# Attention by four heads and 256 queries instead of two heads and 512, with the work beside it in four column tiles

### Which function is being tuned?

```python
# one layer, per sequence: x is [2048, 1024], 16 heads of 64
x = x + attn(layernorm(x))        # qkv = x @ Wqkv + bqkv; causal softmax(q k^T / 8) v; out @ Wproj + bproj
h = layernorm(x)
x = x + (h @ W.T + b) + (h @ V_r) @ C.T      # rank 32
```

### Which lines change?

A batch of attention now has four heads (`q`, two pairs) and 256 queries. A step computes the scores of four heads by 256 queries (still two row tiles of 64), one exponential of 128 x 4 x 256, and, on the diagonal, one mask of 128 x 4 x 128. PV writes 32 output rows for each of four heads in four column tiles: two groups of four matmuls for the two halves of a head's 64 values, and one group of four for the denominators, which stand once for 32 rows. The exact causal area of the scores is the same. The chains beside attention run as four matmuls of 32 columns, the transposes beside it as four of 32 columns for each block, the fold likewise with the low-rank operands padded by zeros to 128 rows. Rows of the attention's output lie in another order, so `Wproj` is loaded in 8 pieces by that order and the V bias in another order. The accumulators' copies `o_sb` and `r_sb` have two buffers. Only the last 2 row tiles of the output projection, not 4, come after attention. The rest of the edits below are left out; they rename indices.

```diff
@@ beside
-    w.unit("Q", 0, 0)
-    w.unit("K", 0, 0)
+    for p in range(2):
+        w.unit("Q", 0, p)
+        w.unit("K", 0, p)
...
-                w.side("LWP")
+                w.side("LWP", 0)
...
             w.unit("WE", dc, oh)
+            if 0 < 2 * dc + oh < KC:
+                w.side("LWP", 2 * dc + oh)
...
-    n = T - 4
+    n = T - 2
@@ schedule
-    batches = [(g, p, b) for g in range(G) for p in range(NP) for b in range(2 * g + 2)]
+    B = T // 2
+    batches = [(g, q, b) for g in range(B) for q in range(NQ) for b in range(g + 1)]
...
+    opens = {w.end_of["P", t, 0] - 2 + half: place[t // 2, NQ - 1, t // 2] + 3 for t in range(T - 2) for half in range(2)}
...
-        while at < mid and (w.items[at][0] <= 2 * credit or j == len(batches) - 1):
+        while at < mid and opens.get(at, 0) <= j and (w.items[at][0] <= 2 * credit or j == len(batches) - 1):
@@ build_nc
-        p_sb = E(nc.sbuf_tensor("p_sb", [128, P_BUFS, 2, 512], BF16))
+        p_sb = E(nc.sbuf_tensor("p_sb", [128, P_BUFS, 4, 256], BF16))
...
-        pv_o = E(nc.psum_tensor("pv_o", [128, 512], F32))
-        pv_d = E(nc.psum_tensor("pv_d", [128, 512], F32))
+        pv_o = E(nc.psum_tensor("pv_o", [128, 2, 256], F32))
+        pv_d = E(nc.psum_tensor("pv_d", [128, 256], F32))
@@ pool_program
-                    e.tensor_tensor(part, part, tri01[:].unsqueeze(1).broadcast_to((128, 2, 128)), ALU.mult).then_inc(s_mask, 1)
+                    e.tensor_tensor(part, part, tri01[:].unsqueeze(1).broadcast_to((128, 4, 128)), ALU.mult).then_inc(s_mask, 1)
@@ tensor_program, chain
-                        for c in (0, 64):
-                            i = e.matmul(bank(n)[c:c + 64, :], lhsT(kc)[:, c:c + 64], rhs(kc), start=(kc == 0),
+                        for c in range(0, 128, 32):
+                            i = e.matmul(bank(n)[c:c + 32, :], lhsT(kc)[:, c:c + 32], rhs(kc), start=(kc == 0),
                                          stop=(kc == KC - 1), tile_position=(0, c), skip_group_check=True)
...
+            def turn(n, t):
+
+                for col in range(0, D, 128):
+                    if n_head <= n < n_mid:
+                        for c in range(0, 128, 32):
+                            i = e.transpose(bank_bf(n)[c:c + 32, col:col + 128], xn_of(t)[:, col + c:col + c + 32], id_b[:],
+                                            tile_position=(0, c))
+                    else:
+                        i = e.transpose(bank_bf(n)[:, col:col + 128], xn_of(t)[:, col:col + 128], id_b[:])
+                return i
@@ tensor_program, WE
-                        e.matmul(bank(n), vrT[:, dc * 128:(dc + 1) * 128], cT[:, oh * 512:(oh + 1) * 512], start=True, stop=False)
+                        for c in range(0, 128, 32):
+                            e.matmul(bank(n)[c:c + 32, :], vrT[:, dc * 128 + c:dc * 128 + c + 32], cT[:, oh * 512:(oh + 1) * 512],
+                                     start=True, stop=False, tile_position=(0, c), skip_group_check=True)
                         for j in range(4):
-                            i = e.matmul(bank(n)[:, j * 128:(j + 1) * 128], w_st[:, 4 * oh + j, dc * 128:(dc + 1) * 128], id_b[:],
-                                         start=False, stop=(j == 3))
+                            for c in range(0, 128, 32):
+                                i = e.matmul(bank(n)[c:c + 32, j * 128:(j + 1) * 128],
+                                             w_st[:, 4 * oh + j, dc * 128 + c:dc * 128 + c + 32], id_b[:],
+                                             start=False, stop=(j == 3), tile_position=(0, c), skip_group_check=True)
@@ tensor_program, S and PV
-                    for hd in range(2):
-                        i = e.matmul(sc[:, n % 2, hd, off:512], k_fm[64 * hd:64 * hd + 64, p, ki * 128:(ki + 1) * 128],
-                                     qa[64 * hd:64 * hd + 64, p, g * 512 + off:(g + 1) * 512], start=True, stop=True,
-                                     tile_position=(64 * hd, 0), skip_group_check=True)
+                    for pp in range(2):
+                        for hd in range(2):
+                            i = e.matmul(sc[:, n % 2, hd, 256 * pp + off:256 * pp + 256],
+                                         k_fm[64 * hd:64 * hd + 64, 2 * q + pp, ki * 128:(ki + 1) * 128],
+                                         qa[64 * hd:64 * hd + 64, 2 * q + pp, g * 256 + off:(g + 1) * 256], start=True, stop=True,
+                                         tile_position=(64 * hd, 0), skip_group_check=True)
...
-                    for hd in range(2):
-                        e.matmul(pv_o[64 * hd:64 * hd + 64, off:512], v_sb[:, ki, (2 * p + hd) * 64:(2 * p + hd + 1) * 64],
-                                 p_sb[:, n % P_BUFS, hd, off:512], start=(ki == 0), stop=(ki == 4 * g + 3),
-                                 tile_position=(0, 64 * hd), skip_group_check=True)
-                    for hd in range(2):
-                        i = e.matmul(pv_d[64 * hd:64 * hd + 64, off:512], ones[:],
-                                     p_sb[:, n % P_BUFS, hd, off:512], start=(ki == 0), stop=(ki == 4 * g + 3),
-                                     tile_position=(0, 64 * hd), skip_group_check=True)
+                    for d in range(2):
+                        for h in range(4):
+                            e.matmul(pv_o[32 * h:32 * h + 32, d, off:256], v_sb[:, ki, 256 * q + 64 * h + 32 * d:256 * q + 64 * h + 32 * d + 32],
+                                     p_sb[:, n % P_BUFS, 2 * (h % 2) + h // 2, off:256], start=(ki == 0 and d == 0),
+                                     stop=(ki == 2 * g + 1), tile_position=(0, 32 * h), skip_group_check=True)
+                    if ki == 0 and m > 0:
+                        pe.wait_ge(s_ld, m)
+                    for h in range(4):
+                        i = e.matmul(pv_d[32 * h:32 * h + 32, off:256], ones[:],
+                                     p_sb[:, n % P_BUFS, 2 * (h % 2) + h // 2, off:256], start=(ki == 0), stop=(ki == 2 * g + 1),
+                                     tile_position=(0, 32 * h), skip_group_check=True)
@@ scalar_program
-                    e.activation(p_sb[:, n % P_BUFS, :, off:512], sc[:, n % 2, :, off:512], AF.Exp, bias=0.0, scale=0.125).then_inc(s_exp, 1)
+                    e.activation(p_sb[:, n % P_BUFS, :, off:256],
+                                 sc[:, n % 2, :, :].rearrange("p b (h c) -> p (b h) c", h=2)[:, :, off:256], AF.Exp, bias=0.0, scale=0.125).then_inc(s_exp, 1)
```

More of the change, by code:

```diff
@@ L17 @@
 NP = H // 2
+NQ = H // 4
 DMA16 = 16
@@ L76, in ln_a, with ln_s, ln_r @@
         w.side("ST", t)
+        w.side("RS", t)
+    def ln_s(t):
+        w.side("ST", t)
+    def ln_r(t):
         w.side("RS", t)
@@ L126, in beside @@
     w.side("LD", 9)
-    for p in range(1, NP):
+    for p in range(2, NP):
         w.unit("Q", 0, p)
@@ L143, in beside @@
             if nxt < T and k % each == 0:
-                ln_a(nxt + k // each)
+                ln_s(nxt + k // each)
             if nxt < T and k % each == 1:
+                ln_r(nxt + k // each)
+            if nxt < T and k % each == 2:
                 ln_b(nxt + k // each)
@@ L171, in stats @@
             w.side("XB", i + 3, 1)
-        ln_a(T + i)
+        ln_s(T + i)
     def norm(i):
@@ L191, in beside @@
     w.unit("P", 1, 0)
+    ln_r(T)
     norm(0)
@@ L195, in beside @@
     w.unit("HT", 0)
+    ln_r(T + 1)
     for i in range(2, n):
@@ L201, in beside @@
         ffn(i - 2, 0)
+        ln_r(T + i)
         w.unit("HT", i - 1)
         ffn(i - 2, 1)
+    norm(n - 1)
+    mid = len(w.items)
     ffn(n - 2, 0)
-    norm(n - 1)
+    w.unit("HT", n - 1)
     ffn(n - 2, 1)
[L207 to L210, removed]
     w.unit("P", n, 0)
@@ L213, in beside @@
     stats(n)
+    ln_r(T + n)
     w.unit("P", n + 1, 0)
+    norm(n)
     w.unit("P", n + 1, 1)
-    norm(n)
     stats(n + 1)
-    w.unit("P", n + 2, 0)
+    ln_r(T + n + 1)
+    ffn(n - 1, 0)
     w.unit("HT", n)
-    w.unit("P", n + 2, 1)
     norm(n + 1)
-    stats(n + 2)
-    w.unit("P", n + 3, 0)
+    ffn(n - 1, 1)
+    ffn(n, 0)
     w.unit("HT", n + 1)
[L225 to L229, removed]
     ffn(n, 1)
-    norm(n + 3)
     ffn(n + 1, 0)
-    w.unit("HT", n + 3)
     ffn(n + 1, 1)
-    for i in (n + 2, n + 3):
-        ffn(i, 0)
-        ffn(i, 1)
     return w, head, mid
@@ L244, in schedule @@
     units = w.numbered()
-    batches = [(g, p, b) for g in range(G) for p in range(NP) for b in range(2 * g + 2)]
+    B = T // 2
+    batches = [(g, q, b) for g in range(B) for q in range(NQ) for b in range(g + 1)]
     place = {x: j for j, x in enumerate(batches)}
-    weight = [sum(0.1 + 0.23 * (4 - max(0, ki - 4 * g)) + (0.3 if ki >= 4 * g else 0.0) for ki in (2 * b, 2 * b + 1))
-              for g, p, b in batches]
-    weight = [x + (0.5 if b == 1 else 0.0) for x, (g, p, b) in zip(weight, batches)]
+    weight = [sum(0.1 + 0.46 * (2 - max(0, ki - 2 * g)) + (0.3 if ki >= 2 * g else 0.0) for ki in (2 * b, 2 * b + 1))
```

(112 more changed lines are left out.)

33 lines of the change are left out of this document (18 added, 15 removed).

### What does the profiler show before the change?

The page is one execution under the profiler, slowest core; times in us unless marked ns, Lnnn a source line. Parts: engine busy times, 40 slices in busy tenths (PEclk is TensorE's granted clock), DMA queues, the critical chain, the costliest instruction groups (busy, mean ns, idle before and its releaser), DMA issues.

```text
span 577.2 us, 12563 instructions; the slowest of 8 cores (571.9 to 577.2 us)
## 1 busy us (share of the span) xinstructions
PE 533.3 (92%) x4545; PEld 246.6 (43%) x4545; DVE 259.8 (45%) x409; ACT 344.7 (60%) x482; POOL 178.6 (31%) x207
## 2 busy tenths in 40 slices
PE   1789899899899999999999999999999999999986
PEld 1344444444344444444444443444444444444443
DVE  5420356655455444333333255635444354443562
ACT  2452556665666665667767666767666575665151
POOL 1210355232121201110112143653535535343351
PEclk9989999999999999999999999999999999999999
DMA  8899900111122110100005464222122221111103
GB/s 180 193 170 163 150 1 2 39 37 37 38 56 56 37 38 1 37 2 2 1 2 79 70 139 81 74 74 68 43 74 76 73 76 74 41 72 40 70 2 145
DMA packets 18077, 37.73 MB, mean 65 GB/s; under 512 B 3401, under 2 KB 9569, under 8 KB 18017
## 3 DMA queue, kind: packets, MB, share of 16 engines
q1 hardware_dynamic: 7601, 26.31, 14.3%
q0 software_dynamic: 10416, 10.62, 13.3%
HBM read 39.15 MB, written 8.39 MB: 82 GB/s over the span
## 4 chain that ended last, share of the span: by engine, by line
PE 77%; ACT 6%; issue 6%; DVE 6%; DMA 4%; DVEq 0%; ACTq 0%; POOL 0%; SPq 0%; POOLq 0%
PE fb L594 36%; PE sc L672 12%; PE pv_o L690 9%; PE pv_d L694 8%; PE sc L597 6%; ACT p_sb L838 4%; PE fb L597 3%; DMA wv<-wqkv 2%; DMA k_fm<-x 1%; DVE stats L719 1%; DVE stats L720 1%; DMA x_in<-x 1%; PE fb L655 1%; ACT xn_b L816 1%; PE fb L643 1%
## 5 line engine op out<-in xcount | busy, mean ns | idle before, releaser
L838 ACT ACTIVATE p_sb<-sc 128x1024 bf16<-128x1024 f32 (+1 forms) x320 | 268.1, 891 | 119.9 <-PE sc L672 119.7
L565 POOL TENSOR_TENSOR p_sb<-p_sb,tri_sb 128x256 bf16<-128x256 bf16 x128 | 87.6, 696 | 281.2 <-ACT p_sb L838 280.2
L690 PE MATMUL pv_o<-p_sb,v_sb 128*64 128x512 bf16 (+3 forms) x640 | 111.4, 349 | 2.5 <-POOL p_sb L565 1.6
L694 PE MATMUL pv_d<-p_sb,ones 128*64 128x512 bf16 (+3 forms) x640 | 109.2, 347 | 0.0
L672 PE MATMUL sc<-qa,k_fm 64*128 64x512 bf16 (+3 forms) x640 | 91.6, 349 | 14.5 <-ACT p_sb L838 11.6
L594 PE MATMUL fb<-wv,xnt 128*64 128x512 bf16 x608 | 76.1, 383 | 1.3 <-DVE wq L793 0.9
L583 POOL TENSOR_TENSOR wq<-wq,bfn_bc 128x512 f32<-128x512 f32 x32 | 40.9, 1300 | 75.1 <-DVE xn_b L736 57.2
L594 PE MATMUL fb<-xnt,wk 128*64 128x512 bf16 x496 | 61.8, 383 | 0.9 <-DVE qa L771 0.9
L594 PE MATMUL fb<-xnt,wq 128*64 128x512 bf16 x496 | 60.9, 382 | 0.0
L672 PEld LDWEIGHTS sc<-qa,k_fm 64*128 64x128 bf16 x640 | 24.9, 93 | 77.0 <-issue 71.0
L690 PEld LDWEIGHTS pv_o<-p_sb,v_sb 128*64 128x64 bf16 x640 | 36.9, 110 | 33.8 <-issue 5.4
(11 more groups left out here) (83 smaller groups left out, 449.5 us busy)
## 6 DMA issues: line engine op xcount, KB each, us to landing
x_in<-x SPq DMA_DIRECT2D x22, 512.0 KB, 3.5
y<-wq SPq DMA_DIRECT2D x16, 512.0 KB, 2.6
xnt<-x SPq DMA_DIRECT2D x6, 512.0 KB, 3.7
k_fm<-x SPq DMA_DIRECT2D x4, 512.0 KB, 8.5
wq<-wqkv POOLq DMA_DIRECT2D x2, 1024.0 KB, 24.3
wk<-wqkv POOLq DMA_DIRECT2D x2, 1024.0 KB, 30.0
wq<-wffn POOLq DMA_DIRECT2D x1, 2048.0 KB, 17.6
wk<-wproj POOLq DMA_DIRECT2D x1, 2048.0 KB, 19.6
```

What stands on the lines that cost most here:

```text
L565: e.tensor_tensor(part, part, tri01[:].unsqueeze(1).broadcast_to((128, 2, 128)), ALU.mult).then_inc(s_mask, 1)
L690: e.matmul(pv_o[64 * hd:64 * hd + 64, off:512], v_sb[:, ki, (2 * p + hd) * 64:(2 * p + hd + 1) * 64], p_sb[:, n % P_BUFS, hd, off:512], st ...
L694: i = e.matmul(pv_d[64 * hd:64 * hd + 64, off:512], ones[:], p_sb[:, n % P_BUFS, hd, off:512], start=(ki == 0), stop=(ki == 4 * g + 3), ti ...
L838: e.activation(p_sb[:, n % P_BUFS, :, off:512], sc[:, n % 2, :, off:512], AF.Exp, bias=0.0, scale=0.125).then_inc(s_exp, 1)
```

### How long did it take before?

| | |
|---|---|
| time, median of 3 runs | 578.4 us (578.05 to 579.16) |
| profiled execution, its own time | 578.71 us |
| its span on the slowest core (all cores) | 577.2 us (571.9 to 577.2) |
| TensorE matmul busy, instructions | 533.3 us (92%), 4545 |
| TensorE weight loads busy, instructions | 246.6 us (43%), 4545 |
| ScalarE busy | 344.7 us (60%) |
| VectorE busy | 259.8 us (45%) |
| GpSimd busy | 178.6 us (31%) |

### What happened to the run time?

New time over old: 0.9525, so faster.

The changed kernel takes 550.3 us (median; 548.8 to 554.6) against 578.2 us, a ratio of 0.9525 (95% interval 0.9486 to 0.9565): 27.9 us less, about 11 us below the forecast of 561 us. The profiled execution, the longest of the four, took 554.6 us, its slowest core 553.0 us. In some executions of the experiments' kernels one die was granted a lower clock and took longer, and the times and ratios given leave these out. The cores now lie far apart, 535.8 to 553.0 us, where they spanned 571.9 to 577.2 us; the fastest core gained 36 us and the slowest 24 us.

A forecast was written before the change was run, and what follows sets the result against it. The prediction took TensorE to bound the kernel, with 77% of the chain that ended last. About 35 us gone against 18 us back gave 561 us, range 548 to 581 us, with chances 0.76 faster, 0.20 slower.

The forecast's parts named there:

- 29 us of the denominators' columns: PV's denominators on TensorE: 139,264 columns cost 58 us; four tiles do them in half, 29 us less.
- 3 us for 16 batches fewer: Attention: some 0.1 us lost from PV to scores and from scores to chain; 144 batches instead of 160 spare 3 us.
- 3 us after attention: Output projection: two row tiles fewer after attention save perhaps 3 us of waits.
- 18 us back: Middle of the costs expected from shorter matmuls, transposes, fold and masks, less vanished mode changes: about 18 us.
- Each short matmul costs at least 0.03 us: TensorE: up to 9 us over some 670 full groups, about 6 us on the diagonal, some 14 us for transposes and fold.
- Mode changes that vanish: Transpose units and the fold on TensorE: vanishing mode changes take about 6 us off their added cost.
- The strongest way to the other side: Loads per 32 columns don't hide: four loads and matmuls take 0.16 us, not 0.107; near 592 us. Slower overall: chance 0.20.
- Masks twice as long on GpSimd: The 32 diagonal batches of attention: masks get twice as long and may hold up PV, 4 us.

### Why was the prediction right in direction and range, and where its sum was wrong?

The prediction counted 35 us gone (29 us of the denominators' columns, 3 us for 16 batches fewer, 3 us after attention) and 18 us back, and forecast 561 us. The time came out at 550.3 us, 11 us lower and near the low end of the stated range.

The main cause of the 27.9 us gained is the denominators' column time on TensorE. They stand once for 32 rows in four column tiles where they stood for 64 in two, which takes away 69,632 column times, 29.0 us. With the denominators' group issued twice, and nothing else of the change undone, the kernel took 572.6 us instead of 550.3 us; by the ratios to the kernel before, 20.8 us of the gain were gone, and 25.9 us on the fastest core.

- **TensorE bounds the kernel, so 29 us of columns are worth 29 us.** Right in the main for the changed kernel, and only half right for the old one. With half of the denominators left out of the old kernel, and its batches as they were, 27.3 us of columns brought 13.5 us; the waits of the scores for ScalarE rose from 11.6 to 16.8 us. With ScalarE's reciprocals cut to half their width as well it was 18.5 us. So ScalarE stood close behind TensorE in the old order, and some 9 us of the columns stayed lost even then. In the changed kernel the wait is 2.4 us, on its slowest core; which part of the change brought it down was not tested alone. The prediction left ScalarE out of its sum; the fall of these waits, 9.2 us, is a gain that it didn't count.

- **Each short matmul costs at least 0.03 us, so some of the gain comes back: PV in full groups, the diagonal, the transposes and the fold, up to 29 us in all.** Wrong, and this is the step that failed. It took the shortest distance in the trace, 0.06 us for two matmuls of 128 columns, for a pace of issue, when 0.053 us of it were the columns. In four tiles 16 matmuls with their loads passed in 0.22 us, 0.014 us each. With the transposes put back on the full array the kernel took 552.7 us, not less. The Trainium skill (TensorE: Matmul & The Clock Gate, section Back-to-back issue gap) gives an issue floor of about 25 ns for a matmul of 1 to 64 columns; these 0.014 us for one of 128 columns, with a weight load each, lie below it, so that floor doesn't hold for matmuls spread over four column tiles here.

- **Mode changes that vanish (between the full array and column tiles) give back about 6 us.** Right in kind and nearly in size. A unit of the fold went from 0.64 us to 0.45 us, 3.0 us over 16 units; a unit of transposes on the full array loses 0.1 us more towards PV than one in four tiles, some 2 us over 21 units. The 0.11 us from PV to scores stayed, as the scores still run in two row tiles. The Trainium skill (TensorEngine Tiling (Array Packing), section Key Properties) says that a change of mode drains the engine; the trace agrees as far as it shows these 0.11 us lost from PV to scores, though not the draining itself.

- **The strongest way to the other side: the loads of 32 columns don't hide, and the time ends near 592 us.** They hide: four matmuls of 256 columns with four loads took 0.11 us, the price of their columns.

- **Masks twice as long on GpSimd may hold up PV: 4 us.** They are longer (1.23 us instead of 0.70 us), but TensorE waited for one only once, 0.6 us.

- **Not foreseen: late instruction fetches, 12.6 us.** TensorE runs 10,050 matmuls instead of 4,545, each with a load, and the fetches of 16 KB went from 38 to 81. While the eight pieces of `Wproj` were loaded the engine stood still in the midst of units for up to 8.1 us at a time, 15.2 us on the slowest core, and ran at half the clock behind the long stops; before the change no stop of this kind was over 1 us. With seven of the eight pieces left out the kernel took 538.6 us, 12.6 us less by the ratios, and the cores drew together to 529.0 to 536.5 us. The Trainium skill (Runtime: NRT & Kernel Launch, section Instruction fetch mechanics) has blocks of 16 KiB, as the trace shows, and calls the cost mostly hidden; beside this load it was not.

- **Not foreseen: the clears, 5.4 us.** Six clears of 0.91 us on VectorE, ahead of the copies that free the banks, held TensorE for 4.4 us, after which it ran at half clock for 3.4 us, 6.8 us on three cores. Spread behind later copies they left a wait of 0.8 us on the fastest core, and the kernel took 546.1 us.

Together: 29 us of columns, 9 us less waiting for ScalarE, 3 us in the fold, about 2 us less idle time after attention (from the last PV to the end 40.8 us became 27.4 us, of which 11.3 us are columns that moved to before it) and some 3 us from 16 batches fewer (an estimate from the 0.21 us that a batch of the old kernel lost from PV to scores and from scores to chain) make 46 us; 12.6 and 5.4 us came back. That leaves 28 us, against 27.9 us measured. This is an account put together from several runs, not a measurement of its own: no run left the load out and spread the clears at once, and of the gains only the columns and the cut transposes were undone alone. By it the 11 us by which the forecast was too high lie in the gains, most of them the shorter waits for ScalarE. The prediction's 18 us of give-back had the right size by luck: the causes it named weren't there, and two others were.

What stays open: whether the fetches are late because the load is now cut into eight pieces with small packets (packets under 512 bytes rose from 3,401 to 6,629) or because TensorE needs its instructions twice as fast; leaving the load out shows only that the stops need a load beside them. And the some 9 us of columns that brought nothing in the old batches aren't put down to one feature of them.

### What carries over to other kernels?

A matmul that fills only part of the array's columns can be worth packing even when it is cut finer, as here in four tiles: read its price from the columns and the number of tiles, and don't take the shortest distance in a trace for a floor before its columns are subtracted. Before column time is counted as gain, look at the engine that ends the next wait; here half of it would have been lost without the other parts of the change, part of it to waits for ScalarE. More and shorter instructions need their fetches: try to place weight loads away from the stretch with the most instructions per microsecond (here the load was left out, not moved), and look for stops between two instructions that wait for nothing.

### What did the runs show of the hardware?

- In four column tiles, matmuls of 128 columns with a weight load each passed at 0.014 us, and of 256 columns at 0.027 us, the column rate in both cases.
- Beside a DMA share of 0.79 (300 to 350 us, slowest core) instruction fetches came up to 12 us after the one before, and TensorE stood still for up to 8.1 us at a time; the same instructions beside a share of 0.18 stalled for at most 3.4 us on a core.
- A clear of 32 rows of 1024 bf16 values took VectorE 0.91 us, longer than its copy of as many from PSUM (0.68 us).
